# Mixed attention: causal positions zeroed by GpSimd on the probabilities, heads interleaved in the values, first step loaded in the stage before

**Profiler page.** The page is one execution under the profiler, slowest core; times in us unless marked ns, Lnnn a source line. Parts: engine busy times, 40 slices in busy tenths (PEclk is TensorE's granted clock), DMA queues, the critical chain, the costliest instruction groups (busy, mean ns, idle before and its releaser), DMA issues. The chain is left out here.

```text
span 2958.9 us, 47907 instructions
## 1 busy us (share of the span) xinstructions
PE 2684.6 (91%) x17026; PEld 1547.5 (52%) x17026; DVE 2098.1 (71%) x5553; ACT 1580.3 (53%) x2120; POOL 677.0 (23%) x731
## 2 busy tenths in 40 slices
PE   7879999998789885999999999999999999975598
PEld 5646666665556663444444444444444444454487
DVE  5668888887354545888888888888888888648454
ACT  3424444343122220687787787777778778821232
POOL 1027777777000001000000000000000000015322
PEclk8989999999899996899999999999999999976799
DMA  7875455443689978334334334334334434043253
GB/s 237 313 219 134 133 137 136 132 130 89 228 297 301 306 268 231 76 72 100 77 73 100 76 74 100 78 73 99 81 70 99 81 71 98 5 110 102 62 129 65
DMA packets 276291, 389.15 MB, mean 132 GB/s; under 512 B 50285, under 2 KB 166347, under 8 KB 271856
## 3 DMA queue, kind: packets, MB, share of 16 engines
q1 hardware_dynamic: 258224, 358.04, 45.2%
q0 software_dynamic: 8640, 11.58, 1.9%
q10 hardware_dynamic: 9216, 16.78, 1.5%
HBM read 225.33 MB, written 164.86 MB: 132 GB/s over the span
## 5 line engine op out<-in xcount | busy, mean ns | idle before, releaser
L1372 ACT ACTIVATE d_prob<-d_pS 128x1024 f32<-128x1024 f32 (+4 forms) x1088 | 1001.7, 955 | 358.1 <-PE d_pS L1451 179.7
L1304 DVE TENSOR_REDUCE d_part<-d_pM 128x1 f32<-128x512 f32 x1040 | 674.5, 686 | 73.1 <-PE d_pM L1422 54.1
L1469 PE MATMUL d_pY<-d_prob,d_v 128*32 128x512 f32 (+4 forms) x4352 | 541.2, 569 | 0.6 <-ACT d_prob L1372 0.6
L1422 PE MATMUL d_pM<-d_kc,d_qc 48*128 48x512 f32 x1288 | 527.1, 466 | 7.5 <-DMA d_kc<-c1h 4.6
L1451 PE MATMUL d_pS<-d_qc,d_kc 49*128 49x512 f32 (+1 forms) x1664 | 484.1, 446 | 14.1 <-ACT d_prob L1372 14.1
L1422 PEld LDWEIGHTS d_pM<-d_kc,d_qc 48*128 48x128 f32 x1288 | 229.7, 189 | 231.7 <-DVE d_part L1304 116.8
L708 ACT ACTIVATE b_prob<-b_pS 128x1024 f32<-128x1024 f32 (+3 forms) x256 | 180.1, 705 | 309.2 <-PE b_pS L761 307.2
L675 DVE RECIPROCAL b_rec<-b_pY 128x128 f32<-128x128 f32 x256 | 243.0, 952 | 75.7 <-PE b_pY L780 75.7
L1284 DVE CUSTOM_DVE_ANT_0 d_larger<-d_pM,d_future 128x384 f32<-128x384 f32 (+3 forms) x512 | 228.0, 488 | 82.5 <-PE d_pM L1410 40.8
L1451 PEld LDWEIGHTS d_pS<-d_qc,d_kc 49*128 49x128 f32 (+1 forms) x1664 | 222.9, 181 | 68.2 <-ACT d_prob L1372 57.2
L655 DVE CUSTOM_DVE_ANT_0 b_masked<-b_pM,b_future 128x128 f32<-128x128 f32 (+3 forms) x512 | 222.9, 460 | 28.3 <-PE b_pM L742 21.8
(11 more groups left out here) (255 smaller groups left out, 4527.2 us busy)
## 6 DMA issues: line engine op xcount, KB each, us to landing
b_q<-q0h SPq DMA_DIRECT2D x128, 256.0 KB, 4.0
d_v<-v SPq DMA_DIRECT2D x32, 1024.0 KB
d_kc<-c1h SPq DMA_DIRECT2D x128, 200.2 KB, 7.0
v<-c_vx SPq DMA_DIRECT2D x32, 768.0 KB
q0h<-a_qh SPq DMA_DIRECT2D x16, 1024.0 KB, 5.0
q0l<-a_ql SPq DMA_DIRECT2D x16, 1024.0 KB, 7.5
b_q<-q0l SPq DMA_DIRECT2D x64, 256.0 KB, 4.2
z<-b_z ACTq DMA_DIRECT2D x64, 256.0 KB, 2.0
```

What stands on the lines that cost most here:

```text
L1304: nc.vector.tensor_reduce(part[k][:, c, n:n + 1], pM[:, slot, :], AX.X, ALU.max, negate=True).then_inc(job_read, 1)
L1372: nc.scalar.activation(prob[0:n, prob_slot(it, c), 2 * j:2 * j + 2, lo:S], pS[0:n, j, :, lo:S], ACT.Exp, scale=HW ** -0.5).then_inc(exp_do ...
L1422: nc.tensor.matmul(pM[:, slot, :], qc[k][half(a, PARTS), j, t * P:(t + 1) * P], kc[k][half(a, PARTS), j, n * S:(n + 1) * S], start=True, s ...
L1469: last = nc.tensor.matmul(pY[32 * h:32 * h + 32, lo:S], v[k][0:n, c, 32 * h:32 * h + 32], prob[0:n, prob_slot(it, c), h, lo:S], start=j == ...
```

**Timings so far.**

| what | value |
| --- | --- |
| time, median of 3 | 2971.04 us (2970.4 to 2971.35) |
| the profiled execution: its time, and its span | 2960.64 us, 2958.9 us |
| busy, share of the span | TensorE 91%, VectorE 71%, ScalarE 53%, GpSimd 23% |
| mean granted TensorE clock | 0.951 of full speed |
| window 1300 to 2500 us (27 steps) | TensorE 1187.49 us busy, VectorE 984.60, ScalarE 952.17, GpSimd 99.25; clock 1.00 |
| window 1160 to 1180 us (the opening) | TensorE 17.18 us busy, VectorE 16.74, ScalarE 0.00; clock 0.50 |
| GpSimd's zeroing of the diagonal in the latent attention (L611), 128x256 | 256 of them, mean 406 ns |
| loads of the value weights in the mixed attention (L1469) | 4352 of 128x32, mean 108 ns |

**Task.**

```python
q = _heads(x @ Wq + bq); k = _heads(x @ Wk + bk); v = _heads(x @ Wv + bv)
att = jnp.einsum('bhqd,bhkd->bhqk', q, k) * scale
att = jnp.where(causal[None, None], att, -jnp.inf)
y = jnp.einsum('bhqk,bhkd->bhqd', jax.nn.softmax(att, axis=-1), v)
qc = _heads(x @ Wcq + bcq)
kc = _heads(cross_input @ Wck + bck); vc = _heads(cross_input @ Wcv + bcv)
attc = jnp.einsum('bhqd,bhkd->bhqk', qc, kc) * scale
y = y + jnp.einsum('bhqk,bhkd->bhqd', jax.nn.softmax(attc, axis=-1), vc)
```

**Patch.** In the mixed attention the mask products are gone; GpSimd sets the future positions of the diagonal block of the probabilities to zero, and the value product of the four self chunks waits for that. The values are stored with the four heads as the innermost index and with one column of ones for each head in place of sixteen, so that a head's weights are 17 elements with a stride of 4. For that, the weights and biases of the values are interleaved by GpSimd at the start of the cross stage, and the stores of the values become 3 a batch in place of 12. The loads of step 0, the preset ones and the mask row move into the cross stage, ahead of its last batch. In the opening, two of three products of the cross maxima over 512 keys use the form that the steps use already for some rows: ScalarE takes the positive part of a product with a difference of keys (GpSimd makes that difference), and VectorE adds and reduces in one instruction. On GpSimd, the sum of the two attention results moves from its own step to the next one.

```diff
+def stack_parts(sp, dst, parts, it, sem):
+
+    for a in range(2):
+        for row, src in enumerate(parts):
+            lo = a * 64 + row * HW
+            sp.dma_start(dst[lo:lo + HW, :, :].bitcast(F32), src[it].rearrange("(j a d) n -> a d j n", j=2, a=2)[a]).then_inc(sem, 16)
+
+
+def load_self(sp, g, qs, ks, it, sem):
+
+    stack_parts(sp, qs, [g["s1h"][0], g["s1h"][0], g["s1l"][0]], it, sem)
+    stack_parts(sp, ks, [g["s1h"][1], g["s1l"][1], g["s1h"][1]], it, sem)
+
+
+def load_cross(sp, g, qc, kc, it, sem):
+
+    stack_parts(sp, qc, [g["s1h"][2], g["s1h"][2], g["s1l"][2]], it, sem)
+    stack_parts(sp, kc, [g["c1h"], g["c1l"], g["c1h"]], it, sem)
+
+
+def load_values(sp, g, v, it, sem):
+
+    head = (CH - 1) * 4 * (HW + 1)
+    flat = v[:, :, :, :].rearrange("p c n h -> p (c n h)")
+    sp.dma_start(flat[:, 0:head], g["v1"][it][:, 0:head]).then_inc(sem, 16)
+    sp.dma_start(flat[0:LAST, head:], g["v1"][it][0:LAST, head:]).then_inc(sem, 16)
...
-        vx = r.sb("c_vx", [P, CH, H1, 2 * HW], F32)
+        vx = r.sb("c_vx", [P, QUADS, CH, HW + 1, 4], F32)
+        wv, wcv = r.sb("c_wv", [P, DC, D], F32), r.sb("c_wcv", [P, D], F32)
+        vbias = r.sb("c_vbias", [P, 2, D], F32)
...
-                for q in range(QUADS):
-                    view = g["v1"][b * QUADS + q].rearrange("p c (h n) -> p c h n", h=4)
-                    sp.dma_start(view[:, TT:CH - 1], vx[:, TT:CH - 1, 4 * q:4 * q + 4, :]).then_inc(cvals_out, 16)
-                    sp.dma_start(view[0:LAST, CH - 1], vx[0:LAST, CH - 1, 4 * q:4 * q + 4, :]).then_inc(cvals_out, 16)
+                view = g["v1"][bass.ds(b * QUADS, QUADS)].rearrange("q p n -> p q n")
+                wide = 4 * (HW + 1)
+                sp.dma_start(view[:, :, TT * wide:(CH - 1) * wide],
+                             vx[:, :, TT:CH - 1, :, :].rearrange("p q c n h -> p q (c n h)")).then_inc(cvals_out, 16)
+                sp.dma_start(view[0:LAST, :, (CH - 1) * wide:CH * wide],
+                             vx[0:LAST, :, CH - 1, :, :].rearrange("p q n h -> p q (n h)")).then_inc(cvals_out, 16)
...
+            sp.wait_ge(ones_set, 2)
+            sp.sem_inc(passed, 1)
+            wait_apart(sp, passed, splits_out[0], 32)
+            wait_apart(sp, passed, splits_out[1], 32)
+            load_self(sp, g, g["d_qs"], g["d_ks"], 0, g["d_in_self"])
+            wait_apart(sp, passed, splits_out[2], 32)
+            wait_apart(sp, passed, keys_out, 64)
+            load_cross(sp, g, g["d_qc"], g["d_kc"], 0, g["d_in_cross"])
+            wait_apart(sp, passed, cvals_out, 32)
+            wait_apart(sp, passed, vals_out, 16)
+            load_values(sp, g, g["d_v"], 0, g["d_in_v"])
             batch(B - 1, False)
...
+            nc.gpsimd.tensor_copy(heads_inside(wcv[:, :]), heads_outside(g["xWcv"][:, :]))
+            for row in range(2):
+                last = nc.gpsimd.tensor_copy(heads_inside(vbias[:, row, :]), heads_outside(g["bias_row"][:, row, :]))
+            last.then_inc(interleaved, 1)
+            for d in range(DC):
+                last = nc.gpsimd.tensor_copy(heads_inside(wv[:, d, :]), heads_outside(g["xWv"][:, d, :]))
+            last.then_inc(interleaved, 1)
+            nc.gpsimd.memset(vx[:, :, :, HW, :], 1.0).then_inc(ones_set, 1)
+            nc.gpsimd.memset(g["d_ks"][:, :, :].bitcast(F32), 1.0)
+            nc.gpsimd.memset(g["d_future"][:, 0:S - P], 0.0)
+            nc.gpsimd.tensor_copy(g["d_future"][:, S - P:S], g["mask_n"][:, :])
+            nc.gpsimd.memset(g["d_kc"][:, :, :].bitcast(F32), 1.0).then_inc(ones_set, 1)
...
-                                vx[0:rows, at, :, 0:HW], pJ[0:rows, n % 4, a * D:(a + 1) * D].rearrange("p (h n) -> p h n", h=H1),
-                                g["bias_row"][0:rows, row, :].rearrange("p (h n) -> p h n", h=H1), ALU.add)
+                                vx[0:rows, :, at, 0:HW, :].rearrange("p q n h -> p q (n h)"),
+                                pJ[0:rows, n % 4, a * D:(a + 1) * D].rearrange("p (q m) -> p q m", q=QUADS),
+                                vbias[0:rows, row, :].rearrange("p (q m) -> p q m", q=QUADS), ALU.add)
...
+            pe.wait_ge(interleaved, 2)
...
-        opening += [add(job, 0) for j in range(2) for t in range(TT) for n in range(NB) for job in pair("cross", n, t, j)]
+        rows_of = [(t, j) for j in range(2) for t in range(TT)]
+        for n, (t, j) in enumerate(rows_of):
+            opening += [add(job, 0) for a in (1, 0) for job in rising(t, j, a)]
+            if n > 0:
+                opening += [add(("leap", *rows_of[n - 1], a), 0) for a in (1, 0)]
+        opening += [add(("leap", *rows_of[-1], a), 0) for a in (1, 0)]
...
-            for n in range(2):
-                sp.wait_ge(ks_set, n + 1)
-                load_self(n)
-                sp.wait_ge(kc_set, n + 1)
-                load_cross(n)
-                load_v(n)
+            row(0, 0)
             sp.wait_ge(ks_set, K)
-            sp.wait_ge(kc_set, K)
-            row(0, 0)
+            sp.wait_ge(kd_set, K)
+            load(1)
+            load_values(sp, g, v[1], 1, in_v[1])
...
+            difference(0)
+            for k in range(1, K):
+                nc.gpsimd.memset(kc[k][:, :, :].bitcast(F32), 1.0).then_inc(kd_set, 1)
             difference(1)
-            for it in range(STEPS):
+            def cut(it, c, j):
+
+                pool.wait_ge(exp_done, (it * CH + c) * 2 + j + 1)
+                diagonal = prob[:, prob_slot(it, c), 2 * j:2 * j + 2, c * P:(c + 1) * P]
+                nc.gpsimd.affine_select(out=diagonal, in_=diagonal, compare_op=ALU.is_ge, fill=0.0, base=0,
+                                        pattern=[[0, 2], [1, P]], channel_multiplier=-1).then_inc(cut_done, 1)
+
+            def add_parts(it):
                 k = it % K
-                if it + 2 < STEPS:
-                    difference(it + 2)
                 pool.wait_ge(mean_done, it + 1)
                 nc.gpsimd.tensor_tensor(z[k][:, :, :], z[k][:, :, :], mean[:, :, :], ALU.add).then_inc(z_ready, 1)
                 pool.wait_ge(z_ready, it + 1)
                 pool.dma_start(g["z1"][it], z[k][:, :, :].rearrange("p a b -> p (a b)")).then_inc(stored[k], 16)
+
+            for it in range(STEPS):
+                for c in range(TT):
+                    for j in range(2):
+                        cut(it, c, j)
+                if it > 0:
+                    add_parts(it - 1)
+                if it + 2 < STEPS:
+                    difference(it + 2)
+            add_parts(STEPS - 1)
...
+                if number in rises:
+                    positive_part(number)
...
-                                            qry[k][half(a, PARTS + 1), j, lo:S], start=True, stop=bool(cross))
-                if not cross:
-                    for s in range(2):
-                        for a in range(2):
-                            last = nc.tensor.matmul(pS[:, j, a, lo:lo + P], g["id_half"][half(a, 64), s, :],
-                                                    g["mask_t_half"][half(a, 64), s, :], start=False, stop=s == 1)
+                                            qry[k][half(a, PARTS + 1), j, lo:S], start=True, stop=True)
...
-                pe.wait_ge(exp_done, (it * CH + c) * 2 + 2)
+                if cross:
+                    pe.wait_ge(exp_done, (it * CH + c) * 2 + 2)
+                else:
+                    pe.wait_ge(cut_done, (it * TT + c) * 2 + 2)
                 for h in range(4):
-                    last = nc.tensor.matmul(pY[32 * h:32 * h + 32, lo:S], v[k][0:n, c, 32 * h:32 * h + 32],
+                    last = nc.tensor.matmul(pY[32 * h:32 * h + HW + 1, lo:S], v[k][0:n, c, :, h],
                                             prob[0:n, prob_slot(it, c), h, lo:S], start=j == 0, stop=c in (TT - 1, CH - 1))
                 last.then_inc(pv_done, 1)
```

More of the change, by code:

```diff
@@ L834, in cross_stage @@
         pJ = r.ps("c_pJ", [P, 4, 512])
-        z_in, x_in, c_in, chain_s, ones_set = (r.sem(n) for n in ("c_z_in", "c_x_in", "c_c_in", "c_chain", "c_ones_set"))
+        z_in, x_in, c_in, chain_s, ones_set, interleaved = (r.sem(n) for n in (
+            "c_z_in", "c_x_in", "c_c_in", "c_chain", "c_ones_set", "c_interleaved"))
         o_done, xn_ready, tr_done, xnT_ready = (r.sem(n) for n in ("c_o_done", "c_xn_ready", "c_tr_done", "c_xnT_ready"))
@@ L906, in batch @@
                 wait_apart(sp, passed, vals, b * NVAL + NVAL)
-                for q in range(QUADS):
-                    view = g["v1"][b * QUADS + q].rearrange("p c (h n) -> p c h n", h=4)
-                    sp.dma_start(view[:, 0:TT], vx[:, 0:TT, 4 * q:4 * q + 4, :]).then_inc(vals_out, 16)
+                sp.dma_start(view[:, :, 0:TT * wide], vx[:, :, 0:TT, :, :].rearrange("p q c n h -> p q (c n h)")).then_inc(vals_out, 16)
             load_context(0)
@@ L915, in _, with heads_inside, heads_outside @@
                 batch(b, True)
+            sp.wait_ge(ones_set, 2)
[9 more added lines that the diff above has]
```

(84 more changed lines are left out.)

**Outcome.** The edit saved 1.5% of the run time.

The median fell from 2970.72 to 2922.87 us (ratio 0.9846, 95% interval 0.9827 to 0.9865): 47.9 us faster, 1.5%. The profiled executions lie 38.8 us apart (spans 2958.9 and 2920.1 us). What follows accounts for these 38.8. So the other 9 us probably lie in clock, but no trace here shows where.

The account below looks back on a forecast made before the run. The prediction took TensorE together with VectorE to bound the mixed stage. It summed 38 us in the steps and 24 us at seam and opening to 62 us off 2971, giving 2909 us, range 2870 to 2942.

Parts of the forecast that it names:

- 38 in the steps: Mixed stage, 32 steps: removing the mask matmuls from the self part gains 1.2 us a step, 38 us.
- VectorE as the next limit: Self part of a step, 9.67 us: VectorE's reductions, turn, tail and sums, about 9.4 us, become the limit.
- 24 at the seam: Seam and opening: early load about 8.6 us, value stores about 5, opening 11; together 24 us.
- the price of the mask products: Self part: 32 mask matmuls a step, busy 3.25 us a step, 104 us in all; not all expected back.
- GpSimd's zeroing: Self part: GpSimd's cut, 0.41 us each in the latent stage, falls between exponential and value product, behind other products.
- The early load and the lighter stores: Seam: early load removes about 8.6 us of waiting for data, fewer and smaller value stores about 5.
- The opening: Opening of mixed attention: one VectorE reduction of three goes to ScalarE, 16 at 0.69 us, 11 us.
- Weight loads with heads interleaved: 4352 value weight loads, 108 ns: four times that adds up to 1400 us, about 3200 total if a fifth shows; slower 0.08.

**Why the range held although its terms did not.**

The forecast was 62 us: 38 in the steps, for mask products taken off TensorE with VectorE as the next limit, and 24 at the seam, where the cross stage ends and the mixed attention opens. Measured were 47.9 us, and 2922.87 us lies in the range of 2870 to 2942. At 1.5% the gain is under the 2% from which a run is called faster here, so that of the three outcomes it was "the same", to which the forecast had given 0.05.

**The steps gave 0.65 us each, not 1.2.** The step that failed is the price of the mask products. It was taken from their busy spans, 87.7 us in 27 steps or 3.25 us a step, and cut by an argument on VectorE. The 1.2 us was not worked out from that argument either: 9.67 us of self part against 9.4 us of VectorE work would leave 0.27. TensorE's products are pipelined: a group of four mask products showed a span of 0.29 us, and the next product started 0.09 to 0.10 us after the group had. For the eight groups of a step that makes 0.8 us, an estimate. Measured, the products cost 0.7 to 1.0 us a step: with each of them made twice a step took 0.74 us more (44.94 against 44.20), and with VectorE's row maxima in the self part shortened, adding them cost 0.99 (44.22 against 43.23). This is the main cause of the small gain in the steps: the products had been cheap. The order of size could have been read from starts in the trace of the kernel before.

The Trainium skill says the same of such spans: in "Perfetto Trace Analysis", Tensor Engine Instruction, the end that a profile shows for a product is computed, not observed. Its "TensorE: Matmul & The Clock Gate" puts a single product of 128 columns on the full array at (398 + 128)/2.4 = 219 ns (Single matmul latency), and the gap between two isolated ones at 128/2.4 + 2.5 = 56 ns, but a stream of pairs of weight load and product at about 81 ns a product (Back-to-back issue gap); it lets products on different row groups run at once (Part 3). The trace agrees with the first, 222 ns as the mean of a mask product. By the others four products on two row halves would take 2 x 56 = 112 or 2 x 81 = 162 ns, estimates from that page, where the trace shows 90 to 100; so here the smaller figure is the nearer one, although each mask product has a weight load of its own.

**VectorE was not the limit that the forecast made it.** The argument was that it reduces almost without a pause in the self part. Eleven reductions a step were shortened from 512 to 128 columns, 4.4 us less work for VectorE. With mask products there, that changed nothing (44.20 and 44.22 us); without them it changed 0.29 us (43.52 and 43.23). A nearly gapless engine was following TensorE, not leading it. So VectorE's reductions did take back a part, about a third of 0.99 us. Another VectorE instruction, the scaling of the attention sums, holds TensorE up for 0.21 us a step after the change and did not before; it stays with short reductions, and no run shows what the step would be without it. The rest of the missing gain was never there.

**GpSimd's zeroing was free, as forecast.** Without any masking a step took 43.53 us, with the zeroing 43.52. Only in the last step, which has no row maxima to fill the wait, it cost 1.2 us (8.26 us of self part against 7.06).

**The seam gave its 24 us, but not where the terms had them, and paid some back.** To the moment when ScalarE first copies a step's sums out of PSUM it was 23.2 us. The early load and the lighter stores gave 17.9 (products from 1149.80 to 1131.88 us; forecast 13.6); no run separates the two. The opening, from the first product to the first exponential, went from 44.6 to 37.9 us, 6.7 where 11 were forecast. Three things made it less. That term priced 16 reductions by their span of 0.69 us, but back to back they followed one another at 0.60: 35 in 21.01 us. Of VectorE's instructions there then came about four in 3.16 us, with pauses for TensorE at half clock. And two presets of ones by VectorE, which had lain in the pause at the seam before, now stood in the opening; TensorE waited 1.90 us for the reduction behind them. The line of the kernel before, and two of the kernel after:

```profile
1164.47 21.01 DVE L1304 TENSOR_REDUCE d_part<-d_pM 128x1 f32<-128x512 f32 x35
```

```profile
1140.37 0.91 DVE L1397 MEMSET d_ks<- 128x1024 f32 x1 [0.16 <-issue]
...
1142.95 1.39 PE L1477 MATMUL d_pM<-d_kd,d_qc 48*128 48x512 f32 x2 [1.90 <-DVE d_part L1362]
```

From the first exponential to the first copy it took 1.4 us more than before (12.6 and 14.0 us). And the first step, from the copy after the self part of step 0 to the same copy of step 1, regular before at 44.2 us, took 47.4: TensorE's clock still was at 1.2 GHz for part of it. In the kernel before, the low clock covered the opening and the first chunks of step 0; the rest of that step met the high one. These are windows of the kernel before (us; busy us and instruction counts of TensorE, weight loads, VectorE, ScalarE, GpSimd; clock; DMA):

```profile
1130.00:1140.00 10.00, 0.00 (x0) 0.00 (x0) 0.00 (x0) 0.00 (x0) 0.00 (x0) 0.60 1.00 342
...
1150.00:1160.00 10.00, 6.51 (x17) 3.51 (x17) 6.96 (x33) 0.00 (x0) 0.00 (x0) 0.50 0.96 153
...
1190.00:1200.00 10.00, 10.00 (x56) 6.04 (x55) 7.44 (x16) 3.67 (x4) 0.00 (x0) 0.50 0.07 21
1200.00:1210.00 10.00, 9.53 (x90) 5.00 (x86) 7.80 (x17) 7.61 (x13) 0.00 (x0) 0.98 0.68 148
```

and of the kernel after:

```profile
1130.00:1140.00 10.00, 6.80 (x19) 3.89 (x19) 7.37 (x37) 0.00 (x0) 7.78 (x3) 0.59 0.05 19
...
1180.00:1190.00 10.00, 10.00 (x51) 5.15 (x51) 5.34 (x17) 6.57 (x9) 0.10 (x1) 0.50 0.92 144
1190.00:1200.00 10.00, 10.00 (x60) 3.85 (x61) 7.32 (x25) 7.06 (x9) 2.39 (x1) 0.84 0.36 72
```

The pause at the seam shrank from 23 to 5.3 us, and the clock fell all the same at about 1132 us, with the last product before it ended at about 1127 us in both kernels. It came back 7 us sooner, products began 18 us sooner, and so 11 us more of TensorE's working time lay in the low clock.

The sum: 23.2 us to the first copy, less 3.2 for the first step; 29 regular steps at 0.65 are 18.9; two short drops of the clock in the kernel before (two steps of 45.4 us) 2.4; less 0.65 in the last step, and 2.0 in the stages behind. That is 38.7, and the spans show 38.8. The medians show 9 us more than the profiles account for. They seem not to hang on the mask products: with the products put back into the changed kernel and the zeroing taken out, the median still was 31 us below the kernel before, where the sum without the steps has 20. That the time came out 14 us from the forecast is thus partly luck: the steps gave half of their term, the parts of the seam missed theirs in opposite directions, and 9 us are not accounted for.

**Weight loads with heads interleaved were not slow.** The strongest case against was that a load of every fourth element would take four times as long: it took 117 ns in place of 108, and the value products took the same (606 and 607 ns at 512 columns). The load also shrank from 32 columns to 17, so the price of the stride by itself is not shown.

**What to carry to other kernels.**

Price a small pipelined product by when the next one starts behind it, not by its span: here 0.10 us for a group of four in place of 0.29. The same held for VectorE's reductions back to back, 0.60 us in place of 0.69. An engine without gaps need not be the one that sets the pace; whether it is, shows when its work is made shorter and nothing else (4.4 us less of it, 0 to 0.29 us gained). A cheap helper instruction in a chain stays free only while other work fills its wait, as the last step showed.

**What the runs showed of the hardware.**

The granted clock fell to half at the seam although TensorE's pause was 5.3 us in place of 23. How long it then stayed there differs between executions that run the same opening. In the profile of the changed kernel it was back at 1193 us and the first step took 47.4 us; with VectorE's row maxima in the self part shortened it was back at 1207 us and the step took 53.1; with these short maxima, the mask products back and no zeroing it was back at 1175 us and the step took 44.2, as a regular one. That is up to 9 us of scatter from one stretch, so differences of that size between single profiles are not to be explained by their edits.
